# Six turns a slab instead of ten, with s turned ahead of them

## The chip, the cores and the metric

The kernel runs on one core of a Trainium2 chip, in float32. The metric is the device time of one launch, in microseconds (us); lower is better. Five engines work side by side, each through its own list of instructions in order, and wait for each other on counting semaphores: TensorE (PE in the profile, with PEld for its weight loads), VectorE (DVE), ScalarE (ACT), GpSimd (POOL) and SyncE (SP, which here only issues transfers).

## The reference

The input `x` has 32 images of 32 channels of 16 by 16. It is normalised in 16 groups of channels; a 3 by 3 convolution with a relu gives a first state `f`, padded to 18 by 18 and flattened to 32 rows of 10368. Then five steps move `f` against one large matrix `W_exp` of 8192 by 10368 (340 MB), and a 1 by 1 convolution and `x` are added at the end.

```
def step(fy, _):
    r = flat_x - fy @ W_exp.T
    e = jnp.sqrt(jnp.sum(r * r))
    grad = -(r / e) @ W_exp
    return (fy - LR * grad, e)
flat_y, energies = jax.lax.scan(step, flat_y, None, length=5)
```

Each step needs `W_exp` twice: once along its 10368 columns (`fy @ W_exp.T`) and once along its 8192 rows (`r @ W_exp`). The scale `1/e` is one number, so it can be applied after the second product, and both products can be made from one reading of the matrix. That is what the kernel does: it reads the matrix five times, once a pass.

## The kernel before

**Tiling.** A pass runs over 43 stretches of rows: a head of 128 rows, then 42 slabs of 192 rows (`XS` = 6 groups of 32). The 10368 columns are cut in four quarters of 2592, one on each group of 32 partitions. A slab arrives in six pieces by width: four of 512 columns, one of 288 and one of 256. Two buffers hold two slabs (`BUFS`), and `load_slab` on SP's queue issues a slab's first four pieces when `main_done` says that the buffer's old slab has been used, and the last two when `last_done` does.

**The work of a slab.** The first product needs the slab with rows and columns exchanged in blocks of 32 by 32. VectorE does that with a stream transpose, called a turn (`turn`, line L420), from `slab` into the single buffer `wT`. Before the change a slab takes ten turns: two for each 512-wide piece (8 blocks, 1536 elements a partition), one for the 288 (9 blocks, 1728 elements) and one for the 256 (8 blocks, 1536). A turn waits until its piece has landed and until TensorE has used that part of `wT` for the slab before (`t_used`).

TensorE's `product1` (L578) multiplies turned blocks into a bank `y_bank`, two instructions a block, 162 a slab. Then `minus_x` (L565) opens the other bank for the next slab, ScalarE copies y out (L352), TensorE's `fold_y` (L589) adds the four quarters in two halves, VectorE turns that sum into `sT` (`turn_s`, L456), and ScalarE squares it for the energy (L355). With `sT` TensorE makes the second product from the unturned slab: `product2` (L601, the four wide pieces, ends with `main_done`) and `product2_last` (L613, the two narrow ones, ends with `last_done`).

**The order around the change.** All engines follow an order written out by hand. VectorE's step for slab S turns the slab's first chunk, then s of slab S-1, then the other nine chunks:

```
def step(p, S, b, loads, xs_last=XS):
    turn(p, S, 0, b, loads)
    turn_s(S - 1, 1 - b, xs_last)
    for n in range(1, CHUNKS):
        turn(p, S, n, b, loads)
```

TensorE's step does `fold_y` of S-1, the first chunk's `product1` (its last block waits for `s_ready`), `product2` and `product2_last` of S-1, and `product1` of the other nine chunks. In the middle of a pass the steps are a hardware loop with two steps in its body.

**The end of a pass.** VectorE turns s of the last slab, the first chunks of the next pass's head in between other work, and the sums `g` out of their banks (L480, L498); TensorE moves them (L653, `move_last` L663), and VectorE adds them to `fT` in six parts (`step_f`, L491). The next pass's `first_step` begins with the parts that are ready. A run of waits that are already met, `2 * FILL[p]` of them, stands in TensorE's list at the start (256) and at the end of the first four passes (24 each).

Of the kernel before, what the change touches and what calls it, by code (L numbers as in the profile page):

```python
# [15 lines left out]
IMG = HP * HP  # L16
# [4 lines left out]
Q = P // QUADS  # L21
# [20 lines left out]
STARTS = [sum(WIDTHS[:n]) for n in range(6)]  # L42
PIECES = len(WIDTHS)
assert sum(WIDTHS) == QUARTER

CHUNKS = 10
PIECE_OF = [0, 0, 1, 1, 2, 2, 3, 3, 4, 5]
CHUNK_AT = [0, 8, 16, 24, 32, 40, 48, 56, 64, 73, BLOCKS]

FILL = [128, 12, 12, 12, 12]  # L50

# [3 lines left out]
QUAD_IMAGES = B // QUADS  # L55
# [3 lines left out]
def build(nc, x_in, w_conv_in, w_pieces, w_left, w_right, head_pieces, head_left, head_right, out):  # L59
# [4 lines left out]
    with ExitStack() as ctx:  # L64
# [3 lines left out]
        def sem(name):  # L68
            return ctx.enter_context(nc.semaphore(name))
# [30 lines left out]
        pair_mean = rest[1][:, QUARTER + QUAD_IMAGES * HW:QUARTER + QUAD_IMAGES * HW + P]  # L100

        x_raw = first_piece[0][:, 0:QUAD_IMAGES * HW]
        EARLY = 6
        xn_pad = wT[:, CHUNK_AT[EARLY] * ROWS:][:, 0:QUAD_IMAGES * IMG].rearrange("p (e s) -> p e s", s=IMG)
        f0_pad = wT[:, CHUNK_AT[EARLY + 2] * ROWS:][:, 0:QUAD_IMAGES * IMG].rearrange("p (e s) -> p e s", s=IMG)
        assert QUAD_IMAGES * IMG <= (CHUNK_AT[EARLY + 2] - CHUNK_AT[EARLY]) * ROWS
        w_conv = squares[:, 0:(TAPS + 1) * C].rearrange("p (t c) -> p t c", c=C)
        ident = wT[:, BLOCKS * ROWS - P:]


        room, at = wT[:, CHUNK_AT[8] * ROWS:], 0
        gT = room[:, 0:QUADS * BANK]
        gT_last = room[:, QUADS * BANK:QUADS * BANK + 2 * HALVES[0]]

# [46 lines left out]
        g_zeroed = sem("g_zeroed")  # L161

        landed = [[sem(f"landed{b}_{n}") for n in range(PIECES)] for b in range(BUFS)]
        x_landed = [sem(f"x_landed{b}") for b in range(BUFS)]
        t_ready = sem("t_ready")
        t_used = sem("t_used")
# [36 lines left out]
        def _(sp):  # L203
            def load_piece(m, p, b, n):
                source = w_pieces[m - 1, n] if n < 4 else (w_left, w_right)[n - 4][m - 1]
                nc.sync.dma_start(piece_of(p, b, n), source).then_inc(landed[b][n], 16)  # L206

            def load_head(p, b):
                for n in range(PIECES):
                    source = head_pieces[0, n] if n < 4 else (head_left, head_right)[n - 4][0]  # L210
                    nc.sync.dma_start(piece_of(p, b, n, HEAD_XS), source).then_inc(landed[b][n], 16)

            for k in range(QUADS):
                sp.dma_start(x_raw[k * C:(k + 1) * C].rearrange("p (i s) -> p i s", s=HW), x_images[k]
# [156 lines left out]
        def _(dve):  # L371
# [34 lines left out]
                                            gn_pair[:, e, 0:1], gn_sd[:, 4, e:e + 1],  # L406
                                            ALU.subtract, ALU.mult).then_inc(xn_done, 1)

            def turn(p, S, n, b, loads, xs=XS, free=False):

                piece = PIECE_OF[n]
                if STARTS[piece] == CHUNK_AT[n] * Q:
                    dve.wait_ge(landed[b][piece], loads * 16)
                if not free:

                    dve.wait_ge(t_used, S * CHUNKS + (n + 1 - CHUNKS))  # L416
                at, blocks = CHUNK_AT[n] - STARTS[piece] // Q, CHUNK_AT[n + 1] - CHUNK_AT[n]
                to = chunk_of_wT(n, xs).rearrange("p (i x d) -> p x i d", x=xs, d=Q)
                of = piece_of(p, b, piece, xs).rearrange("p (x i a) -> p x i a", x=xs, a=Q)[:, :, at:at + blocks]
                nc.vector.transpose(to, of).then_inc(t_ready, 1)  # L420

            for n in range(EARLY):
                turn(0, 0, n, 0, 1, HEAD_XS, free=True)


            dve.wait_ge(borders, 2)
# [4 lines left out]
                                        0.0, None, ALU.max).then_inc(relu_dve, 1)  # L431

            dve.wait_ge(xn_flattened, 1)
            for n in range(EARLY, EARLY + 2):
                turn(0, 0, n, 0, 1, HEAD_XS, free=True)
            for r in range(QUADS):
                dve.wait_ge(byp_psum, r + 1)
# [7 lines left out]
            for n in range(EARLY + 2, CHUNKS):  # L445
# [9 lines left out]
                dve.wait_ge(y_folded, S + 1)  # L455
                nc.vector.transpose(sT[:, 0:cols], y_bank[b][:, 0:cols]).then_inc(s_ready, 1)  # L456

            def step(p, S, b, loads, xs_last=XS):
                turn(p, S, 0, b, loads)
                turn_s(S - 1, 1 - b, xs_last)  # L460
                for n in range(1, CHUNKS):
                    turn(p, S, n, b, loads)

            def pass_end(p):
                last, final, b = p * STEPS + SLABS, p == PASSES - 1, p % 2
                after = last + 1

                def turn_after(*chunks):
                    if not final:
                        for n in chunks:  # L470
                            turn(p + 1, after, n, 1 - b, after // 2 + 1, HEAD_XS)

                turn_s(last, b)
                turn_after(0, 1)
                dve.wait_ge(squared, last + 1)
                nc.vector.tensor_reduce(e_col[:, 0:1], energy[:, :], AXIS_X, ALU.add).then_inc(e_sum, 1)
                turn_after(2, 3, 4, 5, 6)
                dve.wait_ge(main_done, last + 1)
                for q in range(QUADS):
                    nc.vector.transpose(gT[:, q * BANK:(q + 1) * BANK], g_bank[q][:, :]).then_inc(g_turned, 1)  # L480
                dve.wait_ge(e_root, p + 1)
                nc.vector.reciprocal(e_col[:, 2:3], e_col[:, 1:2]).then_inc(e_step, 1)
                dve.wait_ge(e_step, p * 2 + 1)
# [12 lines left out]
                dve.wait_ge(last_done, last + 1)  # L496
                for h in range(2):
                    nc.vector.transpose(gT_last[:, h * HALVES[0]:(h + 1) * HALVES[0]],  # L498
                                        g_bank[4 + h][:, 0:HALVES[0]]).then_inc(g_turned, 1)
                step_f(2)  # L500
                step_f(3)

                turn_after(7, 8)
                step_f(4)
                step_f(5)
                turn_after(9)

            for p in range(PASSES):
                first = p * STEPS
                step(p, first + 1, 1 - p % 2, (first + 1) // 2 + 1, HEAD_XS)  # L510
                with dve.Fori(0, SLABS // 2 - 1) as i:
                    for j in range(2):
                        step(p, i * 2 + (first + 2 + j), (p + j) % 2, i + ((first + 2 + j) // 2 + 1))
                step(p, first + SLABS, p % 2, (first + SLABS) // 2 + 1)
                pass_end(p)

            dve.wait_ge(f_ready, (PASSES + 1) * 6)
# [8 lines left out]
        def _(pe):  # L526
# [41 lines left out]
            def product1(S, n, b, xs=XS, with_s=False):  # L568

                rows = xs * Q  # L570
                y, turned = y_bank[b][:, 0:rows], chunk_of_wT(n, xs)
                pe.wait_ge(t_ready, S * CHUNKS + (n + 1))
                for block in range(CHUNK_AT[n], CHUNK_AT[n + 1]):
                    k, i = block % QUADS, block - CHUNK_AT[n]
                    if with_s and block == CHUNK_AT[n + 1] - 1:

                        pe.wait_ge(s_ready, S)
# [41 lines left out]
            def step(p, S, b, loads_of_next, xs_last=XS, xs_next=XS, first=False):  # L619

                fold_y(S - 1, 1 - b, xs_last)
                product1(S, 0, b, with_s=True)
                product2(p, 1 - b, xs_last, first)
                product2_last(p, 1 - b, xs_last, first)
                for n in range(1, CHUNKS):
                    product1(S, n, b)
                if xs_next:
                    minus_x(S + 1, 1 - b, loads_of_next, xs_next)

            def first_step(p):  # L630
                S, b = p * STEPS, p % 2
                for n in range(CHUNKS):
                    if n == 4 and p > 0:
                        move_last(p - 1)
                    pe.wait_ge(f_ready, p * 6 + (PIECE_OF[n] + 1))
                    product1(S, n, b, HEAD_XS)
                minus_x(S + 1, 1 - b, (S + 1) // 2 + 1)
# [87 lines left out]
```

## Time and profile before

| | |
|---|---|
| time, median of 3 runs | 4158.37 us (4155.64 to 4158.63) |
| the profiled execution | 4153.76 us, span 4152.0 us |
| mean granted TensorE clock | 0.997 of full speed |
| TensorE busy | 95% of the span |
| VectorE busy | 92% |
| HBM read | 1707.52 MB, with 4.47 MB written |

The span is the time between the first and the last instruction of the profiled execution; the time of a run is measured around it and is here 1.76 us longer. A busy share is an average over the span: the start, the slabs of a pass and the ends of the passes have different limits, so a share alone doesn't say what a stage waits for. Releasers ("<-DMA slab<-w_pieces") are inferred from semaphores, and the ends of matmuls are modelled, so that rows of TensorE overlap a little. A timeline row merges neighbours of one kind (its x is their count) and is named after the first.

### The profile page before, as it was taken

How to read it: one execution, taken by the hardware profiler on the slowest of the kernel's cores; microseconds unless marked ns; L12 is line 12 of the kernel's file. 1: busy time of each engine (PE TensorE's matmuls, PEld its weight loads, DVE VectorE, ACT ScalarE, POOL GpSimd, SP SyncE). 2: the span in 40 equal slices, each digit the busy share in tenths (PEclk: the TensorE clock that was granted, in tenths of full speed). 3: DMA queues.
4: the chain of work that ended last, by engine and by line, in shares of the span. 5: the costliest groups of instructions: out<-in, count | busy, mean ns of one | idle time of the engine just before them, and what ended most of it. 6: DMA issues, size and time to landing. Idle time of an engine off the chain costs nothing.

```text
span 4152.0 us, 190196 instructions
## 1 busy us (share of the span) xinstructions
PE 3955.8 (95%) x88180; PEld 2539.9 (61%) x88180; DVE 3810.3 (92%) x2486; ACT 210.9 (5%) x661; POOL 7.3 (0%) x13
## 2 busy tenths in 40 slices
PE   6999999999999999999999999999999999999998
PEld 4666666656666666566666665666666566666665
DVE  6999999999999999999999999999999899999997
ACT  0000000000000000000000000000000000000000
POOL 0000000000000000000000000000000000000000
PEclk9999999999999999999999999999999999999999
DMA  8999999999999999999999999999999999999997
GB/s 308 418 423 422 423 422 423 422 392 422 423 422 423 422 423 423 388 423 423 423 422 423 422 410 385 422 422 423 422 423 423 413 399 422 423 422 423 422 423 296
DMA packets 201550, 1713.55 MB, mean 413 GB/s; under 512 B 24720, under 2 KB 35824, under 8 KB 91120
## 3 DMA queue, kind: packets, MB, share of 16 engines
q1 hardware_dynamic: 190944, 1706.68, 98.8%
q10 hardware_dynamic: 10512, 5.42, 0.5%
q8 instruction: 84, 1.38, 0.1%
q14 instruction: 10, 0.08, 0.0%
HBM read 1707.52 MB, written 4.47 MB: 412 GB/s over the span
## 4 chain that ended last, share of the span: by engine, by line
PE 44%; DMA 42%; DVE 10%; issue 2%; SPq 1%; DVEq 0%; ACT 0%
DMA slab<-w_pieces 42%; PE bank L601 33%; DVE wT L420 9%; PE bank L578 8%; PE bank L613 2%; PE bank L589 1%; SPq L206 0%; DVE fT L491 0%; PE bank L549 0%; DVEq L416 0%; ACT y_sb L352 0%; DMA slab<-x 0%; PE bank L653 0%; DVE wT L480 0%; DMA slab<-f_scratch 0%
## 5 line engine op out<-in xcount | busy, mean ns | idle before, releaser
L420 DVE STREAM_TRANSPOSE wT<-slab 128x1536 f32<-128x1536 f32 (+2 forms) x2150 | 3670.3, 1755 | 258.5 <-DMA slab<-w_pieces 256.7
L578 PE MATMUL bank<-wT,fT 128*32 128x192 f32 (+1 forms) x34830 | 1617.9, 327 | 115.2 <-DVE wT L420 101.2
L578 PEld LDWEIGHTS bank<-wT,fT 128*32 128x32 f32 x34830 | 1124.1, 110 | 606.1 <-DVE wT L420 233.2
L601 PE MATMUL bank<-slab,sT 32*32 32x512 f32 x40960 | 1417.5, 597 | 12.1 <-issue 8.7
L601 PEld LDWEIGHTS bank<-slab,sT 32*32 32x32 f32 x40960 | 757.5, 103 | 543.1 <-issue 274.7
L613 PE MATMUL bank<-slab,sT 64*64 64x256 f32 (+1 forms) x10240 | 668.8, 394 | 1.8 <-issue 1.8
L613 PEld LDWEIGHTS bank<-slab,sT 64*64 64x64 f32 x10240 | 460.1, 133 | 277.0 <-issue 178.6
L352 ACT ACTIVATE y_sb<-bank 128x192 f32<-128x192 f32 (+1 forms) x215 | 70.9, 330 | 3465.4 <-PE bank L578 3465.4
L589 PE MATMUL bank<-y_sb,fold_to 128*128 128x192 f32 (+1 forms) x860 | 196.3, 351 | 26.6 <-ACT y_sb L352 1.3
L589 PEld LDWEIGHTS bank<-y_sb,fold_to 128*128 128x128 f32 x860 | 133.3, 189 | 106.8 <-ACT y_sb L352 106.8
L456 DVE STREAM_TRANSPOSE sT<-bank 128x384 f32<-128x384 f32 (+1 forms) x215 | 117.1, 545 | 33.5 <-PE bank L589 33.5
L355 ACT ACTIVATE squares<-sT 128x384 f32<-128x384 f32 (+1 forms) x215 | 112.3, 523 | 387.7 <-DVE sT L456 387.7
L565 PE MATMUL bank<-x_rows,minus_fold 128*32 128x192 f32 (+1 forms) x430 | 104.5, 325 | 1.2 <-DVE bank L443 1.2
L565 PEld LDWEIGHTS bank<-x_rows,minus_fold 128*32 128x32 f32 x430 | 47.2, 110 | 24.0 <-issue 2.1
L355 ACT ACTIVATION_READ_ACCUMULATOR squares<-sT (+1 forms) x215 | 40.4, 188 | 0.0
L491 DVE SCALAR_TENSOR_TENSOR fT<-bank,e_col,fT 128x512 f32<-128x512 f32 (+2 forms) x30 | 18.2, 650 | 7.8 <-PE bank L653 7.8
L549 PE MATMUL bank<-wT,squares 32*32 32x256 f32 x576 | 15.0, 457 | 7.7 <-issue 4.1
L480 DVE STREAM_TRANSPOSE wT<-bank 128x512 f32<-128x512 f32 x20 | 12.5, 680 | 6.7 <-PE bank L601 6.7
L549 PEld LDWEIGHTS bank<-wT,squares 32*32 32x32 f32 x576 | 10.9, 114 | 11.4 <-issue 9.6
L535 PE MATMUL bank<-gn_mv,slab 128*128 128x16 f32 x2 | 0.6, 368 | 15.6 <-issue 15.6
L430 DVE TENSOR_SCALAR wT<-bank 128x256 f32<-128x256 f32 x2 | 0.8, 422 | 11.3 <-PE bank L549 11.3
L535 PEld LDWEIGHTS bank<-gn_mv,slab 128*128 128x128 f32 x2 | 0.5, 309 | 15.5 <-issue 15.5
(49 smaller groups left out, 65.2 us busy)
## 6 DMA issues: line engine op xcount, KB each, us to landing
slab<-w_pieces SPq DMA_DIRECT2D x840, 1536.0 KB, 12.7
slab<-w_left SPq DMA_DIRECT2D x210, 864.0 KB, 19.5
slab<-w_right SPq DMA_DIRECT2D x210, 768.0 KB, 20.9
slab<-head_pieces SPq DMA_DIRECT2D x20, 1024.0 KB, 10.0
x_rows<-xn_scratch ACTq DMA_DIRECT2D x210, 24.0 KB, 5.4
slab<-head_left SPq DMA_DIRECT2D x5, 576.0 KB, 13.2
slab<-head_right SPq DMA_DIRECT2D x5, 512.0 KB, 14.0
f_scratch<-wT SPq DMA_DIRECT2D x8, 162.0 KB, 2.7
```

The source lines that it names most:

```text
L352: nc.scalar.activation(y_sb[:, 0:xs * Q], y_bank[b][:, 0:xs * Q], ACT.Copy).then_inc(y_copied, 1)
L355: nc.scalar.activation(squares[:, 0:xs * 2 * B], sT[:, 0:xs * 2 * B], ACT.Square, accum_out=energy[:, bass.ds(m, 1)]).then_inc(squared, 1)
L420: nc.vector.transpose(to, of).then_inc(t_ready, 1)
L456: nc.vector.transpose(sT[:, 0:cols], y_bank[b][:, 0:cols]).then_inc(s_ready, 1)
L480: nc.vector.transpose(gT[:, q * BANK:(q + 1) * BANK], g_bank[q][:, :]).then_inc(g_turned, 1)
L491: nc.vector.scalar_tensor_tensor(here, g_bank[n][:, 0:cols], e_col[:, 3:4], here, ALU.mult, ALU.add).then_inc(f_ready, 1)
L549: last = nc.tensor.matmul(banks[4 * h + k][r * C:(r + 1) * C, 0:HW], w_conv[rows, t, :], padded[rows, 2 * r + h, kh:kh + H, kw:kw + H], st ...
L565: nc.tensor.matmul(y_bank[b][0:B, 0:xs * Q], minus_fold[:, :], x_rows[:, b, 0:xs * Q], start=True, stop=False)
L578: done = nc.tensor.matmul(y[k * B:(k + 1) * B], fT[:, block * B:(block + 1) * B], turned[:, i * rows:(i + 1) * rows], start=(0 < block < Q ...
L589: last = nc.tensor.matmul(to[:, half], fold_to[:, half].rearrange("p q b -> p (q b)"), y_sb[:, 0:xs * Q], start=True, stop=True)
L601: last = nc.tensor.matmul(g_bank[q][n * B:(n + 1) * B, :], sT[rows, at:at + B], piece_of(p, b, n, xs)[rows, x * BANK:(x + 1) * BANK], star ...
L613: last = nc.tensor.matmul(g_bank[4 + pair][2 * h * B:2 * (h + 1) * B, 0:HALVES[h]], sT[rows, 2 * x * B:2 * (x + 1) * B], piece_of(p, b, 4 ...
```

## The change

The turns are regrouped so that there is one for each piece of a slab: four of 16 blocks (3072 elements a partition), one of 9 and one of 8 blocks. On VectorE, s of slab S-1 is turned ahead of all turns of slab S. On TensorE, the second product of S-1 stands right behind the fold of y, and `product1` of S, all six chunks of it, stands behind the second product. The head's turns are regrouped in the same way, in the preparation and between the passes. The 512-wide first piece gets semaphores of its own for its two buffers, and the number of waits at the start and between the passes changes from 256 and 24 to 240 and 48.

```
-CHUNKS = 10
-PIECE_OF = [0, 0, 1, 1, 2, 2, 3, 3, 4, 5]
-CHUNK_AT = [0, 8, 16, 24, 32, 40, 48, 56, 64, 73, BLOCKS]
-FILL = [128, 12, 12, 12, 12]
+CHUNKS = PIECES
+PIECE_OF = list(range(PIECES))
+CHUNK_AT = [0, 16, 32, 48, 64, 73, BLOCKS]
+FILL = [120, 24, 24, 24, 24]
...
-            def turn(p, S, n, b, loads, xs=XS, free=False):
+            def turn(p, S, n, b, loads, xs=XS, free=False, firsts=None):
                 piece = PIECE_OF[n]
-                if STARTS[piece] == CHUNK_AT[n] * Q:
+                if n == 0:
+                    dve.wait_ge(head_landed if xs == HEAD_XS else first_landed[(b - p) % 2], firsts * 16)
+                elif STARTS[piece] == CHUNK_AT[n] * Q:
                     dve.wait_ge(landed[b][piece], loads * 16)
...
-            def step(p, S, b, loads, xs_last=XS):
-                turn(p, S, 0, b, loads)
+            def step(p, S, b, loads, firsts, xs_last=XS):
                 turn_s(S - 1, 1 - b, xs_last)
-                for n in range(1, CHUNKS):
-                    turn(p, S, n, b, loads)
+                for n in range(CHUNKS):
+                    turn(p, S, n, b, loads, firsts=firsts)
...
                 turn_s(last, b)
-                turn_after(0, 1)
+                turn_after(0)
...
-                turn_after(2, 3, 4, 5, 6)
+                turn_after(1, 2)
...
-                turn_after(7, 8)
+                turn_after(3, 4)
                 step_f(4)
                 step_f(5)
-                turn_after(9)
+                turn_after(5)
...
                 fold_y(S - 1, 1 - b, xs_last)
-                product1(S, 0, b, with_s=True)
+                pe.wait_ge(consts, 1)
+                pe.wait_ge(s_ready, S)
                 product2(p, 1 - b, xs_last, first)
                 product2_last(p, 1 - b, xs_last, first)
-                for n in range(1, CHUNKS):
+                for n in range(CHUNKS):
                     product1(S, n, b)
...
-                    if n == 4 and p > 0:
+                    if n == 2 and p > 0:
                         move_last(p - 1)
```


## Rows read from the trace of the kernel before

**Rows 1.** The page's first part: busy us (share) xinstructions, by engine.

```profile
PE 3955.8 (95%) x88180; PEld 2539.9 (61%) x88180; DVE 3810.3 (92%) x2486; ACT 210.9 (5%) x661; POOL 7.3 (0%) x13
```

**Rows 2.** Stretches: us; busy PE, PEld, DVE, ACT, POOL; clock; DMA share; GB/s.

```profile
1000.00:1018.90 18.90, 18.28 (x412) 11.78 (x408) 17.64 (x12) 0.95 (x3) 0.00 (x0) 1.00 1.01 422
```

**Rows 3.** Timeline, two slabs: start, duration, engine, line, operation, count, [idle before].

```profile
1001.48 6.96 DVE L420 STREAM_TRANSPOSE wT<-slab 128x1536 f32<-128x1536 f32 x4 [0.25 <-DMA slab<-w_pieces]
...
1008.50 0.86 PE L578 MATMUL bank<-wT,fT 128*32 128x192 f32 x16 [0.19 <-DVE wT L420]
...
1009.19 1.78 DVE L420 STREAM_TRANSPOSE wT<-slab 128x1536 f32<-128x1536 f32 x1 [0.75 <-DMA slab<-w_pieces]
1009.42 0.33 ACT L352 ACTIVATE y_sb<-bank 128x192 f32<-128x192 f32 x1 [16.14 <-PE bank L578]
...
1009.80 0.92 PE L589 MATMUL bank<-y_sb,fold_to 128*128 128x192 f32 x4
1010.89 0.54 DVE L456 STREAM_TRANSPOSE sT<-bank 128x384 f32<-128x384 f32 x1
...
1011.93 6.58 PE L601 MATMUL bank<-slab,sT 32*32 32x512 f32 x192
...
1018.69 1.88 SPq L206 DMA_DIRECT2D slab<-w_pieces  x4
...
1021.50 5.71 PE L578 MATMUL bank<-wT,fT 128*32 128x192 f32 x130
...
1028.10 1.78 DVE L420 STREAM_TRANSPOSE wT<-slab 128x1536 f32<-128x1536 f32 x1 [0.77 <-DMA slab<-w_pieces]
```

**Rows 4.** Timeline, the first slabs of the second pass.

```profile
880.82 0.45 DVE L456 STREAM_TRANSPOSE sT<-bank 128x256 f32<-128x256 f32 x1 [0.27 <-PE bank L589]
881.20 16.87 DVE L420 STREAM_TRANSPOSE wT<-slab 128x1536 f32<-128x1536 f32 x10
...
899.00 0.58 DVE L456 STREAM_TRANSPOSE sT<-bank 128x384 f32<-128x384 f32 x1 [0.93 <-PE bank L589]
...
917.77 0.58 DVE L456 STREAM_TRANSPOSE sT<-bank 128x384 f32<-128x384 f32 x1 [1.40 <-PE bank L589]
```

**Rows 5.** Timeline, the end of the first pass.

```profile
858.63 0.58 DVE L456 STREAM_TRANSPOSE sT<-bank 128x384 f32<-128x384 f32 x1 [2.34 <-PE bank L589]
859.14 2.33 DVE L420 STREAM_TRANSPOSE wT<-slab 128x1024 f32<-128x1024 f32 x2
...
859.27 6.57 PE L601 MATMUL bank<-slab,sT 32*32 32x512 f32 x192 [0.68 <-DVE sT L456]
...
867.13 2.47 DVE L480 STREAM_TRANSPOSE wT<-bank 128x512 f32<-128x512 f32 x4
...
869.85 0.25 PEld L653 LDWEIGHTS bank<-wT,fold 32*32 32x32 f32 x29 [1.07 <-issue]
```

**Rows 6.** Groups by shape: count, busy us, mean ns, idle before in total.

```profile
L420 DVE STREAM_TRANSPOSE wT<-slab 128x1536 f32<-128x1536 f32 x1890 | 3237.2, 1749 | 258.5 <-DMA slab<-w_pieces 256.7 <-PE bank L578 1.4
...
L420 DVE STREAM_TRANSPOSE wT<-slab 128x1728 f32<-128x1728 f32 x210 | 406.5, 1936 | 0.0
...
L420 DVE STREAM_TRANSPOSE wT<-slab 128x1024 f32<-128x1024 f32 x45 | 52.6, 1213 | 0.0
...
L518 DVE STREAM_TRANSPOSE slab<-fT 128x2592 f32<-128x2592 f32 x1 | 2.9, 2878 | 0.0
```

**Rows 7.** Timeline, the start of the kernel.

```profile
15.54 0.50 PEld L535 LDWEIGHTS bank<-gn_mv,slab 128*128 128x128 f32 x2 [15.54 <-issue]
...
81.69 0.54 DVE L456 STREAM_TRANSPOSE sT<-bank 128x384 f32<-128x384 f32 x1
...
82.72 6.44 PE L601 MATMUL bank<-slab,sT 32*32 32x512 f32 x177
...
91.00 3.13 PE L613 MATMUL bank<-slab,sT 64*64 64x288 f32 x48
```

**Rows 8.** Timeline, the last turn of s.

```profile
4124.33 0.58 DVE L456 STREAM_TRANSPOSE sT<-bank 128x384 f32<-128x384 f32 x1 [2.32 <-PE bank L589]
```

More of the change, by code:

```diff
@@ L102, in build @@
         x_raw = first_piece[0][:, 0:QUAD_IMAGES * HW]
-        EARLY = 6
+        EARLY = 3
         xn_pad = wT[:, CHUNK_AT[EARLY] * ROWS:][:, 0:QUAD_IMAGES * IMG].rearrange("p (e s) -> p e s", s=IMG)
-        f0_pad = wT[:, CHUNK_AT[EARLY + 2] * ROWS:][:, 0:QUAD_IMAGES * IMG].rearrange("p (e s) -> p e s", s=IMG)
-        assert QUAD_IMAGES * IMG <= (CHUNK_AT[EARLY + 2] - CHUNK_AT[EARLY]) * ROWS
+        f0_pad = wT[:, CHUNK_AT[EARLY + 1] * ROWS:][:, 0:QUAD_IMAGES * IMG].rearrange("p (e s) -> p e s", s=IMG)
+        assert QUAD_IMAGES * IMG <= (CHUNK_AT[EARLY + 1] - CHUNK_AT[EARLY]) * ROWS
         w_conv = squares[:, 0:(TAPS + 1) * C].rearrange("p (t c) -> p t c", c=C)
         ident = wT[:, BLOCKS * ROWS - P:]
-        room, at = wT[:, CHUNK_AT[8] * ROWS:], 0
+        room, at = wT[:, CHUNK_AT[4] * ROWS:], 0
         gT = room[:, 0:QUADS * BANK]
@@ L163, in build @@
         landed = [[sem(f"landed{b}_{n}") for n in range(PIECES)] for b in range(BUFS)]
+        first_landed = [sem(f"first_landed{m}") for m in range(2)]
+        head_landed = sem("head_landed")
         x_landed = [sem(f"x_landed{b}") for b in range(BUFS)]
@@ L205, in load_piece @@
                 source = w_pieces[m - 1, n] if n < 4 else (w_left, w_right)[n - 4][m - 1]
-                nc.sync.dma_start(piece_of(p, b, n), source).then_inc(landed[b][n], 16)
+                nc.sync.dma_start(piece_of(p, b, n), source).then_inc(landed[b][n] if n else first_landed[(b - p) % 2], 16)
             def load_head(p, b):
@@ L210, in load_head @@
                     source = head_pieces[0, n] if n < 4 else (head_left, head_right)[n - 4][0]
-                    nc.sync.dma_start(piece_of(p, b, n, HEAD_XS), source).then_inc(landed[b][n], 16)
+                    nc.sync.dma_start(piece_of(p, b, n, HEAD_XS), source).then_inc(landed[b][n] if n else head_landed, 16)
             for k in range(QUADS):
@@ L422, in _ @@
             for n in range(EARLY):
-                turn(0, 0, n, 0, 1, HEAD_XS, free=True)
+                turn(0, 0, n, 0, 1, HEAD_XS, free=True, firsts=1)
             dve.wait_ge(borders, 2)
@@ L433, in _ @@
             dve.wait_ge(xn_flattened, 1)
-            for n in range(EARLY, EARLY + 2):
+            for n in range(EARLY, EARLY + 1):
                 turn(0, 0, n, 0, 1, HEAD_XS, free=True)
@@ L444, in _ @@
             dve.wait_ge(f0_stored, 16 * 2 * QUADS)
-            for n in range(EARLY + 2, CHUNKS):
+            for n in range(EARLY + 1, CHUNKS):
                 turn(0, 0, n, 0, 1, HEAD_XS, free=True)
@@ L470, in turn_after @@
                         for n in chunks:
-                            turn(p + 1, after, n, 1 - b, after // 2 + 1, HEAD_XS)
+                            turn(p + 1, after, n, 1 - b, after // 2 + 1, HEAD_XS, firsts=p + 2)
                 turn_s(last, b)
-                turn_after(0, 1)
+                turn_after(0)
                 dve.wait_ge(squared, last + 1)
                 nc.vector.tensor_reduce(e_col[:, 0:1], energy[:, :], AXIS_X, ALU.add).then_inc(e_sum, 1)
-                turn_after(2, 3, 4, 5, 6)
+                turn_after(1, 2)
                 dve.wait_ge(main_done, last + 1)
@@ L501, in pass_end @@
                 step_f(3)
-                turn_after(7, 8)
+                turn_after(3, 4)
                 step_f(4)
                 step_f(5)
-                turn_after(9)
+                turn_after(5)
             for p in range(PASSES):
                 first = p * STEPS
-                step(p, first + 1, 1 - p % 2, (first + 1) // 2 + 1, HEAD_XS)
+                step(p, first + 1, 1 - p % 2, (first + 1) // 2 + 1, p * (SLABS // 2) + 1, HEAD_XS)
                 with dve.Fori(0, SLABS // 2 - 1) as i:
                     for j in range(2):
-                        step(p, i * 2 + (first + 2 + j), (p + j) % 2, i + ((first + 2 + j) // 2 + 1))
-                step(p, first + SLABS, p % 2, (first + SLABS) // 2 + 1)
+                        step(p, i * 2 + (first + 2 + j), (p + j) % 2, i + ((first + 2 + j) // 2 + 1),
+                             i + (p * (SLABS // 2) + 1 + j))
+                step(p, first + SLABS, p % 2, (first + SLABS) // 2 + 1, (p + 1) * (SLABS // 2))
                 pass_end(p)
@@ L566, in minus_x, with product1 @@
                                  start=True, stop=False)
-            def product1(S, n, b, xs=XS, with_s=False):
+            def product1(S, n, b, xs=XS):
                 rows = xs * Q
@@ L574, in product1 @@
                     k, i = block % QUADS, block - CHUNK_AT[n]
-                    if with_s and block == CHUNK_AT[n + 1] - 1:
-                        pe.wait_ge(s_ready, S)
                     done = nc.tensor.matmul(y[k * B:(k + 1) * B], fT[:, block * B:(block + 1) * B],
```

## The prediction, made before the changed kernel ran

> **What bounds the kernel now.** I read the page's shares first, then one slab in the middle of a pass, then the places where its pattern breaks: the first slabs of a pass, the end of a pass, the start. On the page VectorE and TensorE both look nearly full, 92% and 95% [rows 1], which does not say which of them sets the pace. The table by stretch does: in one slab of 18.90 us the transfers' share is 1.01 at 422 GB/s, VectorE is busy for 17.64 and TensorE for 18.28, at a granted clock of 1.00 [rows 2]. The timeline shows how the three are coupled. The same turn comes back after 1028.10 - 1009.19 = 18.91 us, and VectorE waits for a piece to land ahead of it (0.75, 0.77, and 0.25 in the middle) [rows 3]. So a slab now takes what its transfer takes, with VectorE 1.3 us and TensorE 0.6 us below that. It is nearly a tie of three.
>
> The second thing to see is the handover at the end of a slab. VectorE's last turn ends at 1001.48 + 6.96 = 1008.44. TensorE then multiplies that chunk (1008.50, 0.86), ScalarE copies y (1009.42, 0.33), TensorE folds it (1009.80, 0.92), and s can be turned at about 1010.76 [rows 3]: 2.32 us in which nothing of this slab is left for VectorE. Before the change it turns the next slab's first chunk there (1009.19, 1.78), so that s starts at 1010.89 with hardly any idle time.
>
> The third is the start of a pass, where the slabs are already there: 899.00 to 917.77 is 18.77 us, VectorE turns ten chunks without a gap in 16.87, and still waits 1.40 for the fold [rows 4]. So without the transfers TensorE's own chain is next, only just below 18.9.
>
> **The change, part by part.**
>
> *s ahead of all turns.* VectorE's list is in order, so nothing stands between its last turn of a slab and the turn of s, and the 2.32 us are no longer covered. What is queued behind that wait is all six turns of the next slab, and TensorE's first product waits for those. The trace shows this order once a pass, at its end, where no chunk stands ahead of s: VectorE waits 2.34 us for the fold, and the first turn follows 859.14 - 858.63 = 0.51 after s starts [rows 5]; at 899.00 it follows after 0.50 [rows 4]. Cost of a slab's end: 2.33 + 0.50.
>
> *Ten turns become six.* The elements stay the same. The ten turns of 881.20 take 16.87 and hold one slab's worth (nine of 1536, one of 1728) [rows 4]. What a dropped turn saves is its fixed cost, as far as the overlap with its neighbour does not hide it already. The nearest rows put an element at (1936 - 1749) / 192 = 0.97 ns and at (2878 - 1213) / 1568 = 1.06 ns [rows 6]; with 1.04 a turn of 1749 ns has 0.15 us that do not grow with its size. Of these 0.09 are hidden: ten durations sum to 9 x 1.749 + 1.936 = 17.68, and nine overlaps make 16.87 of them. That leaves 0.06 a turn, 0.24 a slab. Bounds: 0, if the wider turn pays again, and 0.16 a turn, 0.64 a slab, if an element costs 0.97. I take 0.24, since the 1.04 lies between both pairs.
>
> The Trainium skill (VectorE: DVE Perf Modes, section The TRN2 errata) gives a single operation a measured fixed term of about 150 cycles at 0.96 GHz; as an estimate that is 0.156 us a turn and 0.62 a slab, by which the forecast below would be some 4200. The trace has about that in a turn's duration, but turns in a row start closer together than they last, and the spacing sets this loop.
>
> *VectorE's cycle after.* 0.50 + (16.87 - 0.24) + 2.33 = 19.46 us a slab. It is a closed ring (s, six turns, last chunk's product, copy, fold, s) and needs nothing else to be late.
>
> *Second product right behind the fold.* At the end of the pass the second product starts 859.27 - 858.63 = 0.64 after s starts [rows 5]. From there to the first product it is 1021.50 - 1011.93 = 9.57, and the first product goes at 5.71 / 130 = 0.044 an instruction [rows 3]. So, counted from the start of s, the five chunks ahead of the last (146 instructions) are done at 0.64 + 9.57 + 6.41 = 16.6. VectorE's last turn ends at 0.50 + 16.63 = 17.13. TensorE waits for VectorE by 0.5, and its own ring would take 0.64 + 9.57 + 7.11 + 1.4 (copy and fold, 1009.36 to 1010.76 [rows 3]) = 18.7. The extra wait on `consts` has long been met; one such wait costs at most 15.54 / 256 = 0.06 [rows 7] and lies under the turn of s. If that cover were gone, it would be 0.06 x 210 = 13 us in all.
>
> *Transfers.* `main_done` comes 0.64 + 6.5 = 7.1 after the start of s; today the pieces are issued at 1018.69 - 1010.89 = 7.80 after it [rows 3]. The earlier issue buys nothing: at 19.46 a slab the transfers, which need 18.9, have 0.6 to spare, so VectorE's waits for landings go away, and the 1.3 us of them are already counted (the ring holds no such wait). The semaphores of the first pieces move no work.
>
> *Between the passes* (four times). 24 more waits at 0.06 are 1.46, on TensorE's path between the second product and the move: that starts at 869.85, while the turned sums were ready at 867.13 + 2.47 = 869.60 [rows 5], so the 24 of today are just not covered. And one more head turn, of 1024 elements, falls behind the updates of `fT`: 2.33 - 1.21 = 1.12 [rows 5, 6]. Together 2.6; bounds 0 (another cover) and 4. The start has 16 waits fewer: -0.97 [rows 7].
>
> *The sum.* The first pass: from 81.69 [rows 7] to 858.63 [rows 5] it is 776.9 for 41 slabs, and 41 x 19.46 = 797.9 after: +21.0, less 1.0 at the start. The other four: a pass takes (4124.33 - 858.63) / 4 = 816.4 [rows 5, 8], of which 880.82 - 858.63 = 22.2 is the end and the rest 794.2, or 18.91 a slab. After: 22.2 + 2.6 + 42 x 19.46 = 842.1, +25.7, four times 102.8. Sum +122.8 on the profiled 4153.76: 4276.6. The median of the runs shown lies 4.6 above that execution, so I forecast 4279 us, 2.9% slower.
>
> **The rivals.**
>
> *Hidden anyway (not slower).* The transfers keep setting 18.9, because what the turns save pays for the uncovered wait. It decides where the six turns take no more than 18.91 - 0.50 - 2.33 = 16.08, that is where a dropped turn saves 0.20. For it: the gap to the transfers is only 0.55 a slab. Against it: the largest saving that the rows allow is 0.16. Time: 4158 + 4 x 2.6 - 1 = 4168, and 4158 with the ends of the passes covered.
>
> *A larger saving.* The wider turns save up to 0.16 each: the ring is 19.06, 0.40 shorter than in the forecast, and 209 slabs of it make 4279 - 84 = 4195. Still slower; the 0.97 speaks for it, the 1.06 against.
>
> *TensorE becomes the bound.* It has 0.5 of slack in a slab. In the first slab of the loop the second product took 91.00 - 82.72 = 8.28 instead of 6.58 [rows 7, 3], 1.7 more, with gaps that no semaphore explains. If the new order brought such gaps to every slab, its ring would be 20.4: 209 x 1.5 + 9 on 4158 = 4480; with half of it, 19.55, some 4300. For it: TensorE's list changes its length and place. Against it: in the steady slabs these gaps are absent today.
>
> The bigger handover itself is not the price, though the Trainium skill speaks against it (Perfetto Trace Analysis, section Optimizing Scalar/DVE Operations: where VectorE is not saturated but causes bubbles elsewhere, breaking instructions up may let work finish sooner). Here TensorE is in its second product until 10.2, and the third big turn is over at about 10.3; the last chunk is as small as before.
>
> **How the numbers follow.** Forecast 0.79, larger saving 0.09, TensorE the bound 0.08, hidden 0.04. The likeliest's own range: no saving a turn gives 19.70, +50; the ring's other terms are uncertain by 0.1, 21; the ends by 10. On the low side stand the 84 of the larger saving. Over the cases I give 4190 to 4350: it leaves out the hidden case and TensorE's upper half. A run of this kernel can tell 0.2% (some 8 us). Faster needs the hidden case and a gain at the ends besides: 0.01. Same is the hidden case: 0.03. Slower: 0.96.
>
> **What would show it.** In the profile after: each turn of s preceded by an idle stretch of about 2.3 us put down to the fold's line, some 490 in total; a slab's period of 19.46 in the middle of a pass; turns of 3072 elements, 840 of them, of about 3.34 us; VectorE's waits for landings nearly gone; the transfers' share at 0.97 and about 410 GB/s; TensorE waiting some 0.5 a slab for the last chunk; a pass's end of about 25. The prediction is wrong if the wait ahead of s is under 1.7 us, if a turn of 3072 takes 3.1 or 3.6, or if TensorE runs into the last chunk without a wait.

## The result, and the profile after

The changed kernel takes 4285.61 us (median; 4284.72 to 4286.11) where the kernel before, run on the same chip, takes 4157.01: a ratio of 1.0311 [1.0298, 1.0324], 3.1% slower. The forecast was 4279. The profiled execution has a span of 4284.3 us and a time of 4286.11, at a mean granted clock of 0.997, the same as before; the clock has no part in the difference.

The page of the changed kernel, the first part (busy us by engine) and the group of the turns of s (count; busy us, mean ns; idle before in total, and what ended it), beside [rows 1]; the last line is the same group in the kernel before:

```profile
PE 3905.6 (91%) x88180; PEld 2539.0 (59%) x88180; DVE 3713.5 (87%) x1626; ACT 210.4 (5%) x661; POOL 7.3 (0%) x13
...
L461 DVE STREAM_TRANSPOSE sT<-bank 128x384 f32<-128x384 f32 (+1 forms) x215 | 124.5, 579 | 511.3 <-PE bank L591 511.3
...
L456 DVE STREAM_TRANSPOSE sT<-bank 128x384 f32<-128x384 f32 (+1 forms) x215 | 117.1, 545 | 33.5 <-PE bank L589 33.5
```

Both engines that were nearly full are now less full: VectorE went from 92% to 87%, TensorE from 95% to 91%. No single engine became the bound; a wait between engines did. VectorE stands idle for 511 us ahead of its 215 turns of s, where it was 33.5 before, all of it put down to the fold on TensorE. On the same page the chain of work that ended last runs through VectorE for 49% of the span.

The table by stretch for one slab in the middle of a pass (us; busy PE, PEld, DVE, ACT, POOL with counts; clock; DMA share; GB/s), to be held against [rows 2]:

```profile
1020.00:1039.46 19.46, 18.07 (x408) 11.79 (x408) 17.14 (x8) 0.95 (x3) 0.00 (x0) 1.00 1.00 410
```

The slab takes 19.46 us instead of 18.90, and the same bytes come at 410 GB/s instead of 422. The transfers' share is still 1.00, so that share doesn't tell a transfer that sets the pace from one with 0.6 us to spare. The GB/s and VectorE's waits for landings do. The groups of the turns by shape show those waits, beside [rows 6]:

```profile
L425 DVE STREAM_TRANSPOSE wT<-slab 128x3072 f32<-128x3072 f32 x840 | 2754.6, 3335 | 3.2 <-DMA slab<-w_pieces 3.2
...
L425 DVE STREAM_TRANSPOSE wT<-slab 128x1728 f32<-128x1728 f32 x210 | 406.5, 1936 | 0.0
L425 DVE STREAM_TRANSPOSE wT<-slab 128x1536 f32<-128x1536 f32 x210 | 364.6, 1736 | 0.0
```

VectorE waited 256.7 us for landings before and 3.2 now. A turn of 3072 elements takes 3.335 us.

The timeline of the changed kernel, one slab of the second pass (start, duration, engine, line, operation, count, [idle before]), beside [rows 3]:

```profile
1000.49 0.58 DVE L461 STREAM_TRANSPOSE sT<-bank 128x384 f32<-128x384 f32 x1 [2.32 <-PE bank L591]
1000.99 16.63 DVE L425 STREAM_TRANSPOSE wT<-slab 128x3072 f32<-128x3072 f32 x6
...
1001.22 6.57 PE L603 MATMUL bank<-slab,sT 32*32 32x512 f32 x192 [0.77 <-DVE sT L461]
...
1010.77 6.41 PE L580 MATMUL bank<-wT,fT 128*32 128x192 f32 x146
...
1017.68 0.86 PE L580 MATMUL bank<-wT,fT 128*32 128x192 f32 x16 [0.49 <-DVE wT L425]
...
1018.61 0.33 ACT L354 ACTIVATE y_sb<-bank 128x192 f32<-128x192 f32 x1 [16.79 <-PE bank L580]
...
1018.99 0.92 PE L591 MATMUL bank<-y_sb,fold_to 128*128 128x192 f32 x4
1019.95 0.58 DVE L461 STREAM_TRANSPOSE sT<-bank 128x384 f32<-128x384 f32 x1 [2.32 <-PE bank L591]
```

Read it as a ring. s is turned at 1000.49, the first wide turn follows 0.50 later, the six take 16.63, TensorE waits 0.49 for the last of them, multiplies that chunk, ScalarE copies, TensorE folds, and s comes again at 1019.95 after VectorE has been idle for 2.32. That is 19.46, and nothing in it waits for a transfer. TensorE's second product starts 0.73 after s, and its first product of the next slab 9.55 after that.

The ends of the passes, here the first one, beside [rows 5]:

```profile
857.51 0.58 DVE L461 STREAM_TRANSPOSE sT<-bank 128x384 f32<-128x384 f32 x1 [2.32 <-PE bank L591]
...
865.02 2.23 PE L603 MATMUL bank<-slab,sT 32*32 32x512 f32 x51 [1.44 <-issue]
...
878.63 0.58 DVE L461 STREAM_TRANSPOSE sT<-bank 128x384 f32<-128x384 f32 x1 [3.99 <-PE bank L591]
...
886.10 3.13 PE L615 MATMUL bank<-slab,sT 64*64 64x288 f32 x48
...
890.56 0.27 PEld L657 LDWEIGHTS bank<-wT,fold 32*32 32x32 f32 x32 [1.85 <-issue]
...
902.60 0.45 DVE L461 STREAM_TRANSPOSE sT<-bank 128x256 f32<-128x256 f32 x1 [1.93 <-PE bank L591]
```

From the last turn of s in the pass (878.63) to the first of the next one (902.60) it is 23.97 (22.2 before). The second product's last part ends at 886.10 + 3.13 = 889.23 and the move of the sums begins at 890.56, so the 24 extra waits cost at most 1.33 here; E7, which has the waits of before, puts them at 0.9 a pass end. The last slab of the pass takes 878.63 - 857.51 = 21.12 rather than 19.46. Inside it the second product has a gap of 1.44 us that no semaphore ends (865.02).

### The profile page after: what moved, and what is told of

The parts are those of the page before. It is cut to its first block, busy times and chain, and to the rows that moved or that the text cites. A ratio compares the mean times of both kernels' runs of the same rounds, so it can differ in the third digit from the quotient of the medians.

```text
span 4284.3 us, 188326 instructions
## 1 busy us (share of the span) xinstructions
PE 3905.6 (91%) x88180; PEld 2539.0 (59%) x88180; DVE 3713.5 (87%) x1626; ACT 210.4 (5%) x661; POOL 7.3 (0%) x13
## 3 DMA queue, kind: packets, MB, share of 16 engines
q8 instruction: 84, 1.38, 0.1%
## 4 chain that ended last, share of the span: by engine, by line
DVE 49%; issue 29%; PE 16%; DMA 3%; ACT 2%; DVEq 1%; SPq 0%
DVE wT L425 48%; PE bank L580 6%; PE bank L591 5%; PE bank L603 3%; DMA slab<-w_left 2%; ACT y_sb L354 2%; PE bank L615 1%; DVE sT L461 1%; DVEq L421 0%; DMA slab<-w_pieces 0%; DVE fT L495 0%; DVEq L515 0%; PE bank L554 0%; DMA slab<-x 0%; PE bank L657 0%
## 5 line engine op out<-in xcount | busy, mean ns | idle before, releaser
L425 DVE STREAM_TRANSPOSE wT<-slab 128x3072 f32<-128x3072 f32 (+1 forms) x1290 | 3551.5, 2815 | 3.2 <-DMA slab<-w_pieces 3.2
L580 PE MATMUL bank<-wT,fT 128*32 128x192 f32 (+1 forms) x34830 | 1556.9, 327 | 131.2 <-DVE wT L425 117.1
L580 PEld LDWEIGHTS bank<-wT,fT 128*32 128x32 f32 x34830 | 1099.0, 110 | 605.5 <-DVE wT L425 235.2
L603 PEld LDWEIGHTS bank<-slab,sT 32*32 32x32 f32 x40960 | 783.7, 103 | 673.5 <-issue 414.2
L495 DVE SCALAR_TENSOR_TENSOR fT<-bank,e_col,fT 128x512 f32<-128x512 f32 (+2 forms) x30 | 18.2, 649 | 13.5 <-PE bank L657 13.5
L554 PE MATMUL bank<-wT,squares 32*32 32x256 f32 x576 | 13.9, 438 | 7.1 <-DVE wT L407 3.5
```

The lines of the kernel that those rows point to most:

```text
L554: last = nc.tensor.matmul(banks[4 * h + k][r * C:(r + 1) * C, 0:HW], w_conv[rows, t, :], padded[rows, 2 * r + h, kh:kh + H, kw:kw + H], st ...
L603: last = nc.tensor.matmul(g_bank[q][n * B:(n + 1) * B, :], sT[rows, at:at + B], piece_of(p, b, n, xs)[rows, x * BANK:(x + 1) * BANK], star ...
```

## The experiments

Eight kernels ran. Ratios are to the kernel before, run on the same chip: 4155.84 us for E1 to E4, 4156.09 for E5 to E8. Each edit is against the changed kernel unless it names another.

### E1: the new order with the ten turns of before

```
-CHUNKS = PIECES
-PIECE_OF = list(range(PIECES))
-CHUNK_AT = [0, 16, 32, 48, 64, 73, BLOCKS]
+CHUNKS = 10
+PIECE_OF = [0, 0, 1, 1, 2, 2, 3, 3, 4, 5]
+CHUNK_AT = [0, 8, 16, 24, 32, 40, 48, 56, 64, 73, BLOCKS]
```

The head's turns between the passes are regrouped to fit. The rest is the changed kernel.

> Ten turns a slab as before the change, but s ahead of them and the second product right behind the fold, as after it. Theory (the wait for the fold, no longer covered, closes VectorE's ring): 0.50 + 16.87 + 2.33 = 19.70 us a slab, 0.24 longer than with six turns, so about 4286 + 209 x 0.24 = 4336 us. Rival (the wider turns, handed over in bigger parts, cost the time): back to the 4157 of before. Rival (TensorE's new order costs it): about 4286, as TensorE's ring does not know the number of turns.

Measured: 4330.92 us (4328.88 to 4333.40), ratio 1.0423 [1.0405, 1.0440]. The timeline of one slab:

```profile
1012.21 0.58 DVE L461 STREAM_TRANSPOSE sT<-bank 128x384 f32<-128x384 f32 x1 [2.32 <-PE bank L591]
1012.72 16.87 DVE L425 STREAM_TRANSPOSE wT<-slab 128x1536 f32<-128x1536 f32 x10
...
1031.91 0.58 DVE L461 STREAM_TRANSPOSE sT<-bank 128x384 f32<-128x384 f32 x1 [2.32 <-PE bank L591]
```

The ten turns take 16.87, as they did at 881.20 in [rows 4], and the six of the changed kernel 16.63. Four dropped turns save 0.24, and 4330.92 - 4285.61 = 45.3 us agrees with 210 slabs of it (50). The wait of 2.32 is the same. So the regrouping gained what it could, 1%, and the new order with ten turns costs 4.2%.

### E2: the six turns with the order of before on both engines

```
 VectorE, step
+                turn(p, S, 0, b, loads, firsts=firsts)
                 turn_s(S - 1, 1 - b, xs_last)
-                for n in range(CHUNKS):
+                for n in range(1, CHUNKS):
...
 TensorE, step
-                pe.wait_ge(consts, 1)
-                pe.wait_ge(s_ready, S)
+                product1(S, 0, b, with_s=True)
...
-                for n in range(CHUNKS):
+                for n in range(1, CHUNKS):
```

> Six turns a slab, but both engines in the order of before: the first piece's turn ahead of s, and its first product ahead of the second product. Theory: VectorE's ring is open (the turn of 3.34 covers the 2.33), but s and the first product now wait for that wide turn: counted from the end of a slab's last turn, the wide turn ends at 3.34, its product at 4.85, the second product at 14.4, the other 130 first-product instructions at 20.1, less 0.92 for the last chunk's product: TensorE's ring is 19.2 us a slab, so about 4157 + 209 x 0.31 = 4222 us. Rival (bigger handovers are the whole cost): 4280 or more. Rival (the order is the whole cost): 4157.

Measured: 4442.73 us (4437.63 to 4453.98), ratio 1.0696 [1.0676, 1.0716]. This missed twice. In the middle of the second pass a slab takes 18.92, not 19.2. VectorE is ahead of TensorE there: it begins the wide turn 1.2 us before the first product of the slab before has ended (1290.27 + 5.71 = 1295.98), and my working had put the two one behind the other.

```profile
1290.27 5.71 PE L583 MATMUL bank<-wT,fT 128*32 128x192 f32 x130
1294.75 3.38 DVE L425 STREAM_TRANSPOSE wT<-slab 128x3072 f32<-128x3072 f32 x1 [0.81 <-DMA slab<-w_pieces]
```

And the last pass is far longer than the others: from the last turn of s of one pass to that of the next, the second to fourth passes take 823 to 830 us and the last takes 1056 (873.65, 1696.65, 2525.55, 3355.09, 4411.39). The 1085 us that the expectation of E6 names for it is near what it takes with the end of the kernel counted in (1084), and so isn't the like of 823 to 829. The timeline of TensorE in the last pass shows gaps without a semaphore ahead of the fold:

```profile
3637.38 0.49 PE L571 MATMUL bank<-x_rows,minus_fold 128*32 128x192 f32 x2
3643.56 1.32 PE L594 MATMUL bank<-y_sb,fold_to 128*128 128x192 f32 x3 [5.69 <-issue]
3649.02 0.69 PE L594 MATMUL bank<-y_sb,fold_to 128*128 128x192 f32 x1 [4.14 <-issue]
```

The page's row of the transfers that bring instructions (loads, MB, share) changed with it; in before and in the changed kernel it reads 84 and 1.38:

```profile
q8 instruction: 255, 4.18, 0.4%
```

E6 and E7 take that up.

### E3: half a piece ahead of s

```
-CHUNKS = PIECES
-PIECE_OF = list(range(PIECES))
-CHUNK_AT = [0, 16, 32, 48, 64, 73, BLOCKS]
+CHUNKS = 7
+PIECE_OF = [0, 0, 1, 2, 3, 4, 5]
+CHUNK_AT = [0, 8, 16, 32, 48, 64, 73, BLOCKS]
...
 VectorE, step
+                turn(p, S, 0, b, loads, firsts=firsts)
                 turn_s(S - 1, 1 - b, xs_last)
-                for n in range(CHUNKS):
+                for n in range(1, CHUNKS):
```

TensorE keeps the new order: its second product stands right behind the fold.

> As after the change, but the first piece is turned in two halves and the first half (1.74 us) stands ahead of s on VectorE; TensorE keeps the new order (second product right behind the fold). Theory: the half turn covers most of the 2.33, VectorE's ring is 0.50 + 16.69 + 0.59 = 17.8, TensorE's 18.7, so the transfers set 18.9 again: about 4157 us (4145 to 4170). Rival (wide turns cost it): 4270 or more. Rival (TensorE's new order costs it): 4286.

Measured: 4161.57 us (4158.92 to 4164.58), ratio 1.0013 [1.0004, 1.0023]. The timeline, two slabs:

```profile
1014.53 1.78 DVE L425 STREAM_TRANSPOSE wT<-slab 128x1536 f32<-128x1536 f32 x1 [0.83 <-DMA slab<-w_pieces]
...
1016.23 0.54 DVE L461 STREAM_TRANSPOSE sT<-bank 128x384 f32<-128x384 f32 x1
...
1033.44 1.78 DVE L425 STREAM_TRANSPOSE wT<-slab 128x1536 f32<-128x1536 f32 x1 [0.82 <-DMA slab<-w_pieces]
...
1035.14 0.54 DVE L461 STREAM_TRANSPOSE sT<-bank 128x384 f32<-128x384 f32 x1
```

The period is 18.91 again, s has no wait ahead of it, and VectorE waits 0.8 us for a landing, as in [rows 3]. One turn of 1.78 us in front of s takes away 124 us of the 129. Since TensorE has its new order here, that half of the change costs nothing that shows in the middle of a pass. What keeps this kernel from being faster than before lies at the ends of the passes: the first takes 26.2 us (858.30 to 884.46) against 22.2, and the four together 101.1 against 91.0.

### E4: the last piece in two turns

```
-CHUNKS = PIECES
-PIECE_OF = list(range(PIECES))
-CHUNK_AT = [0, 16, 32, 48, 64, 73, BLOCKS]
+CHUNKS = 7
+PIECE_OF = [0, 1, 2, 3, 4, 5, 5]
+CHUNK_AT = [0, 16, 32, 48, 64, 73, 77, BLOCKS]
```

The order is that of the changed kernel. Only the chunk that stands last in the ring is smaller.

> As after the change, but the last piece (8 blocks) is turned in two turns of 4 blocks, so there are seven turns. Theory: VectorE's ring contains the product of the last chunk only; with 4 blocks instead of 8 it is shorter by 8 x 0.044 = 0.35, and the extra turn adds 0.06: 19.17 a slab, so about 4286 - 209 x 0.29 = 4225 us (to 4240, where TensorE's gaps at the ends of the loop come through). Rival (what counts is the number of turns): 4286 + 209 x 0.06 = 4299 us.

Measured: 4229.15 us (4227.90 to 4233.16), ratio 1.0179 [1.0162, 1.0196]. The timeline, one slab:

```profile
1010.30 0.58 DVE L461 STREAM_TRANSPOSE sT<-bank 128x384 f32<-128x384 f32 x1 [1.99 <-PE bank L591]
1010.81 16.69 DVE L425 STREAM_TRANSPOSE wT<-slab 128x3072 f32<-128x3072 f32 x7
...
1027.56 0.53 PE L580 MATMUL bank<-wT,fT 128*32 128x192 f32 x8 [0.23 <-DVE wT L425]
...
1029.50 0.58 DVE L461 STREAM_TRANSPOSE sT<-bank 128x384 f32<-128x384 f32 x1 [1.99 <-PE bank L591]
```

One more turn adds 0.06 to the turns (16.69), and still the slab is shorter by 0.26, since the product of the last chunk is 0.53 instead of 0.86 and the wait ahead of s 1.99 instead of 2.32. If VectorE's own work set the time, one more turn would have made it longer. Only the ring says that it gets shorter, and by as much: 4285.61 - 4229.15 = 56.5 us over 210 slabs is 0.27.

### E5: the whole first piece ahead of s

```
 VectorE, step, of the changed kernel
+                turn(p, S, 0, b, loads, firsts=firsts)
                 turn_s(S - 1, 1 - b, xs_last)
-                for n in range(CHUNKS):
+                for n in range(1, CHUNKS):
```

> As after the change, with one edit: VectorE turns the first piece (the whole one, 3.34 us) ahead of s, as before the change. TensorE keeps the new order, the turns stay six. Theory: VectorE's ring is open again; TensorE's own ring has no term of that turn, because VectorE runs ahead of it, and stays at 18.7, so the transfers set 18.9: 4157 plus the longer ends of the passes (4 x 1.8), about 4164 us. Rival (a wide turn ahead of s delays s by 1.0 us a slab and TensorE with it): 19.6 a slab, about 4300 us. Rival (the six wide turns or TensorE's new order are the price): 4286.

Measured: 4179.24 us (4177.47 to 4185.24), ratio 1.0054 [1.0039, 1.0070]. In the middle of a pass a slab takes 18.85 to 18.93, with 0.79 of waiting for landings ahead of the first piece: as good as E3. The edit touches VectorE's order alone, with the six turns, TensorE's order and the number of waits of the changed kernel, and it gives back 106 of the 129 us. Over E3, and over the 4164 of the theory, it loses some 15 to 18 us in the first and last slabs and at the ends of the passes (861.08 to 887.90 is 26.8; slabs there take 19.96 and 20.66). The size of the covering turn doesn't matter in the steady slabs.

### E6: E2 with its list placed elsewhere

```
 TensorE, step, of E2
+                pe.wait_ge(consts, 1)
                 product1(S, 0, b, with_s=True)
```

E2 had dropped the wait on `consts`; here it stays, so that each step of TensorE has one instruction more, a wait that has long been met.

> The six turns in the old order of both engines again, with one met wait more in each of TensorE's steps, so that its list is as long as after the change. In the run without it the last pass took 1085 us instead of the 823 to 829 of the passes before, with 255 instead of 84 loads of instructions and gaps of 4 to 6 us with no semaphore ahead of the fold. Theory (where the loop's code lies decides whether it is loaded again in each trip): 84 loads, the last pass as long as the others, about 4210 us. Rival (the old order with wide turns is slow in itself): 4440 again.

Measured: 4194.68 us (4186.66 to 4215.33), ratio 1.0108 [1.0082, 1.0134]. The page's row of instruction loads:

```profile
q8 instruction: 84, 1.38, 0.1%
```

248 us are gone by an instruction that does no work, and the loads are 84 again. Most slabs in the middle take 18.8 to 19.1, with short runs of 19.3 to 20.1 among them. By the turns of s in the traces, the 34.5 us that the span lies above before are 21 in the 42 slabs of the five passes and 13.5 at the four ends (859.41 to 885.32 is 25.9). Why some slabs in the middle are longer stays open.

### E7: the changed kernel with the waits of before

```
-FILL = [120, 24, 24, 24, 24]
+FILL = [128, 12, 12, 12, 12]
```

> As after the change, with the 256 and 24 met waits of before in TensorE's list instead of 240 and 48. Theory: the move at the end of a pass starts up to 1.3 us earlier, four times, and the start is 1 to 3 us later: 4281 to 4287 us. Rival (the waits place the loop's code): code loads appear and a pass or more gets some 260 us longer, 4500 us or more.

Measured: 4550.38 us (4544.27 to 4556.62), ratio 1.0952 [1.0935, 1.0969]: 265 us longer than the changed kernel. The page's slices of GB/s and its row of instruction loads:

```profile
GB/s 317 418 410 411 410 410 410 396 384 410 410 411 412 411 410 368 412 411 410 410 410 410 388 392 410 410 411 412 410 394 350 310 307 306 310 285 310 307 299 238
...
q8 instruction: 255, 4.18, 0.4%
```

The rate falls from 410 to some 305 in the last quarter of the span, which is the last pass, and there alone. The transfers' table for 100 us within that pass (two slabs being 52.8) shows the loads of instructions; in the changed kernel's last pass, 3500 to 3600, there is no such row:

```profile
q8 instruction: 16, 0.26, 1.0%
```

So the rival held: the met waits are no idle padding. Their number sets where the loops of the later passes lie in TensorE's list, and at one of the five loops every trip (two slabs) brings its instructions in again: 171 loads more, for 20 trips. That the loads come with the place of the code is the reading that E2, E6 and E7 share; the only edit here is the number of met waits. The engine stands for 5.4 and 4.8 us ahead of the fold meanwhile (3599.69, 3652.49), put down to no semaphore, and its granted clock is lower too. The row by stretch of that pass (clock, DMA share and GB/s at its end) and the fold:

```profile
3500.00:4480.00 980.00, 779.31 (x15192) 470.06 (x15196) 634.66 (x260) 35.01 (x111) 0.00 (x0) 0.87 0.75 302
...
3599.69 1.64 PE L591 MATMUL bank<-y_sb,fold_to 128*128 128x192 f32 x4 [5.41 <-issue]
```

The clock is 0.87 on average, against 1.00 in the slabs of the changed kernel's last pass from 3500 to 4200, and 0.50, the lower of its two levels (1.2 and 2.4 GHz), from 3600 to 3603, behind a stop of TensorE of 5.4 us; the fold takes 1.64 there instead of 0.92. A trip takes 52.8 instead of 2 x 19.46. In the one from 3599.69 the stops without a semaphore (5.41, 1.76, 2.08) are 9.3 of these 13.9, and most of the rest is a second product that is slower behind the stop (1.94 + 8.24 instead of 6.57). So the 265 us are the stops and the clock together.

### E8: E3 with the starts and ends put in order

```
 of E3
-                if p < PASSES - 1:
-                    fill(p + 1)
...
                     done.then_inc(g_moved, 1)
+                if p < PASSES - 1:
+                    fill(2 * FILL[p + 1])
...
+                turn_after(4)
                 step_f(0)
...
-                turn_after(4, 5)
+                turn_after(5)
```

The waits between the passes stand behind the move of the sums rather than ahead of it, the head's next turn is made while VectorE waits for that move, and 64 of the 240 waits at the start are moved behind the statistics product.

> The kernel with the first half piece ahead of s (4162 us measured), and at the start and at the ends of the passes: TensorE's met waits between the passes stand behind the move instead of ahead of it, the head's fourth piece is turned while VectorE waits for the move, and 64 of the 240 met waits at the start stand behind the statistics' product. Theory: 1.3 and 1.8 us less at four ends and 3 us less at the start, about 4147 us, below the 4156 of the kernel before. Rival (transfers hide the ends too): 4159.

Measured: 4154.17 us (4149.28 to 4160.34), ratio 0.9997 [0.9988, 1.0006]. The end of the first pass:

```profile
856.58 0.58 DVE L461 STREAM_TRANSPOSE sT<-bank 128x384 f32<-128x384 f32 x1 [5.05 <-PE bank L594]
...
867.19 2.31 DVE L425 STREAM_TRANSPOSE wT<-slab 128x2048 f32<-128x2048 f32 x1
...
867.67 1.36 PE L658 MATMUL bank<-wT,fold 32*32 32x512 f32 x32
...
878.71 0.45 DVE L461 STREAM_TRANSPOSE sT<-bank 128x256 f32<-128x256 f32 x1 [0.99 <-PE bank L594]
```

It takes 878.71 - 856.58 = 22.13, where E3 needs 26.2, and the move starts at 867.67, as the second product ends. That is the lowest time of these versions, 3% below the changed kernel, and a tie with the kernel before. Of the 15 us that I expected over E3 some 7 came (9.2 between the profiled executions). The first end is 4.0 shorter and no measure of the others: the four take 22.13, 23.06, 23.67 and 23.42, together 8.8 less than in E3. The start gives 1.6, and the slabs take 1.0 back. So the ends were sized too high, at 3.1 each, where 2.2 came, and the start, at 3.

## Why the prediction was right, and where a term was off

- **s ahead of all turns.** Right. 2.33 of idle time a slab was predicted, 2.32 is there, 0.50 to the next turn. E5 and E3 show that this is the cause: one turn put back in front of s, and nothing else, returns 106 of the 129 us (E5), and half a piece there returns all but 5 (E3, with one turn more).
- **Ten turns become six.** Right: 0.24 a slab, seen directly in E1 against the changed kernel. A further element costs (3335 - 1749) / 1536 = 1.03 ns, where 1.04 was taken. The Trainium skill (VectorE: DVE Perf Modes, section The TRN2 errata) gives a single operation a fixed term of about 150 cycles, by which the time would have been some 4200; the trace doesn't bear that out as a spacing, where a dropped turn saves 0.06.
- **VectorE's cycle.** Right: 19.46 forecast and measured, and E4 shows that the ring, last chunk's product included, is what is being measured.
- **Second product right behind the fold.** Right in the steady slabs: TensorE waits 0.49 for the last chunk (0.5 forecast), the second product starts 0.73 after s (0.64). In E3, at the start of a pass where nothing else is late, TensorE's own ring shows as 18.67 (941.35, 960.02, 978.69); 18.7 was worked out.
- **Transfers.** The waits for landings went and the rate fell to 410 GB/s, as forecast. The share at 0.97 was wrong: it stays at 1.00.
- **Start and ends.** The start gained 3.3 us instead of 1.0 (81.69 to 78.35 at the first turn of s of a full slab). The statistics product comes 0.83 earlier, for 16 waits fewer. The rest goes with these waits too: in E7, which has the 256 of before and is otherwise the changed kernel, that turn of s comes at 82.03, so the new order by itself gains nothing there. How 16 waits make 3.7 us of it stays open. The four ends between the passes take 24.66 on average; 22.2 + 2.6 = 24.8 was forecast, and that this agrees is in part luck. The 22.2 is the first end alone; the four of before average 22.74, so an end grew by 1.9 and not by 2.6. In E7 the ends average 23.72: the 24 waits cost 0.9 (1.46 was forecast) and the later head turn and what goes with it 1.0 (1.12).
- **The sum.** The last step doesn't add up: 4276.6 and the 4.6 by which the median lay above the profiled execution make 4281, not 4279. The 4.6 did not come either, as the changed kernel's median lies 0.5 below its profiled execution. Without it, 4274.8 was forecast for the span, and 4284.3 came, 9.5 more. The first pass agrees by luck: its last turn of s was forecast for 878.6 and came at 878.63, as the 2.4 that the start gained beyond the forecast went into slabs that were longer than 19.46. The step that was mis-sized is "42 x 19.46" a pass: 817.3 was forecast for 42 slabs, and the four later passes take 818.61, 818.04, 819.29 and 823.53, together 10.2 too much (the ends take 0.6 back). It sits in two or three slabs of each pass: the last takes 20.17, 19.63, 20.81 and 20.89, the third some 20.2, and in the last pass 23.78. The timeline of VectorE in the changed kernel shows that one:

```profile
3452.52 0.58 DVE L461 STREAM_TRANSPOSE sT<-bank 128x384 f32<-128x384 f32 x1 [2.32 <-PE bank L591]
...
3472.57 0.58 DVE L461 STREAM_TRANSPOSE sT<-bank 128x384 f32<-128x384 f32 x1 [2.92 <-PE bank L591]
...
3496.35 0.58 DVE L461 STREAM_TRANSPOSE sT<-bank 128x384 f32<-128x384 f32 x1 [6.53 <-PE bank L591]
```

Ahead of s VectorE waits 6.53 instead of 2.32, as TensorE comes late. These slabs are the first and last around the hardware loop, where TensorE has gaps with no semaphore, of which the prediction knew one ([rows 7], 8.28 instead of 6.58). Such a gap is hidden by TensorE's slack of 0.5 up to that size and then lengthens the slab. In the slab of 23.78 it is 2.69, and the granted clock is at its lower level, 0.50, for the 3.4 us behind the gap. The timeline of TensorE there, and the row of instruction loads from 3470 to 3497:

```profile
3479.33 5.65 PE L603 MATMUL bank<-slab,sT 32*32 32x512 f32 x103 [2.69 <-issue]
...
q8 instruction: 4, 0.07, 1.0%
```

Of the 84 loads of the kernel 6 fall at the start and the others in the first three and the last two slabs of each pass. The slabs between have none and take 19.46 each. So the gaps stand where loads do; that a load causes them is likely and was not tested. The trace of before had these long slabs too (20.32 and 20.37 for the third slab of the third and fourth pass), but slabs of 18.38 beside them hid them in the mean of 18.91, and the prediction put 19.46 for all 42. The rival "TensorE becomes the bound" had the mechanism, but priced it for every slab, where it acts in two or three.

What the prediction did not see is that its treatment of the waits was only half the story. It priced 24 more of them at a pass's end and 16 fewer at the start, as so much time each. That they also place the loops in TensorE's list, worth 265 us here, only E7 showed; that it stayed out of the result is due to the numbers that the change chose.

## What to carry to other kernels

On an engine that works in order, look at what stands ahead of a wait before moving it: the work that seems to be in the way is the cover, and taking it out puts the wait into the ring of dependent steps. Add up that ring (here s, turns, last chunk, copy, fold) beside what each engine and the transfers need for a round, from the spacing of instructions and not from their durations; merging turns saved 0.06 each by spacing, not the 0.15 that a duration suggests. Here a turn in front of s (E3, E5) and a small chunk at the end (E4) were worth more than four turns fewer (E1): 124, 106 and 56 us against 45. After any edit of a long loop, compare the count of instruction loads on the page.

## What the runs showed of the hardware

An edit of no work can cost 6%: shifting the place of TensorE's loops by some met waits raised the instruction loads from 84 to 255 (E7; in E2 together with an order), and one wait a step undid it (E6). A load is 1.38 MB / 84 = 16.4 KB. The Trainium skill (Advanced Engine Details and Errata, section ISA Cache) states 128 KB of instructions on TensorE, in lines of 16 KB with 256 instructions; the loads' size agrees, while no run here shows the 128 KB. As an estimate from that page of the Trainium skill and the 408 products and 408 weight loads a slab, a loop body of two slabs has 6.4 such lines without its waits, of the eight that 128 KB would hold, near enough to the whole that its place could decide. That fits the trips without a load in the changed kernel, and no run here tests it.

A DMA share of 1.00 or 1.01 held at 422 and at 410 GB/s: here it is no measure of how near the transfers are to their limit.
